# A kernel of pairwise dot products on one core: a ring of three loads in place of four, and a TensorE loop of six units in place of eight

## The chip, the core and the metric

The kernel runs on one core of a Trainium2 chip. A core has TensorE (PE, matrix products, with its weight loads shown as PEld), VectorE (DVE), ScalarE (ACT), GpSimd (POOL) and SyncE (SP), and 16 DMA engines that move data between the chip's main memory (HBM) and the on-chip memory SBUF. TensorE writes its results to a second on-chip memory, PSUM. The metric is the time of the whole kernel on the device in microseconds; lower is better.

## The reference

The input `x` has 16,384 samples of 32 features with 128 numbers each, in fp32. For each sample the output holds the dot products of all 496 pairs of different features:

```
dot = jnp.einsum('bnd,bmd->bnm', x, x)
iu, ju = jnp.triu_indices(N, k=1)
flat = dot[:, iu, ju]
```

So 268.4 MB are read and 32.5 MB are written.

## The kernel before

The input lies in HBM with the 128 numbers of a feature down the partitions. One column of `x` is one feature of one sample, so four samples make a tile of 128 columns. A matmul (line 95) takes 64 columns, two samples, both as weights and as moving operand, and gives a block of 64 x 64 in PSUM: the dot products within each sample, and those across the two, which are not used. A unit is 32 tiles, that is 64 such matmuls; a fp32 matmul of the program shows in the trace as two matmuls and two weight loads. There are 128 units. Two units share the two slots of `gram` in PSUM in turn.

For each unit VectorE does two transposes out of PSUM into `turned` (line 115), and ScalarE does four copies of 496 columns, which keep one of each pair, into `packed` (line 126). Fourteen units make a group, which SyncE stores with one DMA of 3.5 MB (line 151). The last two units go out by themselves (line 178).

A load brings two units, 4 MB, into one of four places of the ring `x` (line 163). There are 64 loads, all issued by SyncE, in order, in straight code. Load n takes the place of load n-4, so SyncE waits (`dots_ready`) until the matmuls of load n-4 are done; on the same queue stand the stores of the groups, which wait for ScalarE (`pairs_packed`). The last load comes in four DMAs of 1 MB with a semaphore each, so that its matmuls can begin when a quarter is there.

TensorE's program is a loop (`pe.Fori`, line 98) over 16 turns. Its body holds the four places of the ring one after the other, two units each, written out: 8 units, 512 matmuls of the program. Before a unit TensorE waits for the transposes of the unit two before it (`squares_turned`, line 86), before a load for `x_loaded`. VectorE and ScalarE have loops of their own (lines 107 and 134) with small bodies.

Of the kernel before, what the change touches and what calls it, by code (L numbers as in the profile page):

```python
# [12 lines left out]
MEMBERS = 2  # L13
# [20 lines left out]
UNITS_PER_LOAD = 2  # L34
LOADS = UNITS // UNITS_PER_LOAD
LOAD_COLS = UNITS_PER_LOAD * UNIT_COLS
LOAD_RING = 4
PARTS = 4
PART_COLS = LOAD_COLS // PARTS
TILES_PER_PART = PART_COLS // TILE_COLS  # L40
PE_TURN = LOAD_RING * UNITS_PER_LOAD


UNITS_PER_GROUP = 14
# [7 lines left out]
def pairwise_dots_kernel(nc: bass.Bass, x_dram: bass.AP, out: bass.AP, last_out: bass.AP):  # L52

    fp32 = mybir.dt.float32
    ctx = ExitStack()
    with ctx:  # L56
        def sem(name):
            return ctx.enter_context(nc.semaphore(name))

        x = ctx.enter_context(nc.sbuf_tensor("x", [DIM, LOAD_RING, LOAD_COLS], fp32))  # L60
        turned = ctx.enter_context(nc.sbuf_tensor("turned", [PARTITIONS, MEMBERS, SQUARE_DOTS], fp32))
        packed = ctx.enter_context(nc.sbuf_tensor("packed", [PARTITIONS, PACKS, UNITS_PER_GROUP, PAIRS], fp32))
        last = ctx.enter_context(nc.sbuf_tensor("last", [PARTITIONS, LAST_UNITS, PAIRS], fp32))
        gram = ctx.enter_context(nc.psum_tensor("gram", [PARTITIONS, SLOTS, UNIT_DOTS], fp32))

        x_loaded = [sem(f"x_loaded{b}") for b in range(LOAD_RING)]
        later_loaded = [sem(f"later_loaded{part}") for part in range(1, PARTS)]
        dots_ready = sem("dots_ready")  # L70


        squares_turned = sem("squares_turned")
        pairs_packed = sem("pairs_packed")

        stored = [sem(f"stored{b}") for b in range(PACKS)]
        last_stored = sem("last_stored")

        block = ctx.enter_context(nc.Block())

        @block.tensor
        def _(pe):
            def dots(b, unit, turn):
                slot = unit % SLOTS

                pe.wait_ge(squares_turned, (turn * PE_TURN + b * UNITS_PER_LOAD + unit + 1) * MEMBERS)
                for t in range(TILES_PER_UNIT):
                    part, other = divmod(unit * TILES_PER_UNIT + t, TILES_PER_PART)
                    if b == LOAD_RING - 1 and part > 0 and other == 0:
                        pe.wait_ge(later_loaded[part - 1], turn * 16 + 16)  # L90
                    for half in range(TILE_COLS // PAIR_COLS):
                        first = unit * UNIT_COLS + t * TILE_COLS + half * PAIR_COLS
                        cols = slice(first, first + PAIR_COLS)
                        own = gram[half * PAIR_COLS:(half + 1) * PAIR_COLS, slot, t * PAIR_COLS:(t + 1) * PAIR_COLS]
                        done = nc.tensor.matmul(own, x[:, b, cols], x[:, b, cols], start=True, stop=True)  # L95
                done.then_inc(dots_ready, 1)

            with pe.Fori(0, LOADS // LOAD_RING) as turn:
                for b in range(LOAD_RING):
                    pe.wait_ge(x_loaded[b], turn * 16 + 16)  # L100
                    for unit in range(UNITS_PER_LOAD):
                        dots(b, unit, turn)

        @block.vector
        def _(dve):
            dve.sem_inc(squares_turned, SLOTS * MEMBERS)
            with dve.Fori(0, UNITS // SLOTS) as turn:  # L107
                for slot in range(SLOTS):
                    dve.wait_ge(dots_ready, turn * SLOTS + slot + 1)
                    for m in range(MEMBERS):  # L110

                        dve.wait_ge(pairs_packed, (turn * SLOTS + slot) * MEMBERS + m + 1)  # L112
                        squares = gram[:, slot, :].rearrange("p (t m j) -> p m j t", m=MEMBERS, j=FEATS)[:, m]
                        rows = turned[:, m, :].rearrange("p (j i) -> p j i", i=FEATS)
                        nc.vector.transpose(rows, squares).then_inc(squares_turned, 1)  # L115

        @block.scalar
        def _(act):
            def pack(units, place):
                for m in range(MEMBERS):  # L120
                    act.wait_ge(squares_turned, (units + SLOTS) * MEMBERS + m + 1)
                    for s in range(m, SAMPLES_PER_TILE, MEMBERS):
                        rows = slice(s * FEATS, (s + 1) * FEATS)
                        after = turned[rows, m, 1:1 + RUNS * DIAGONAL].rearrange("p (j c) -> p j c", c=DIAGONAL)
                        to = place(rows).rearrange("p (j c) -> p j c", c=RUN)
                        done = nc.scalar.copy(to, after[:, :, 0:RUN])  # L126
                    done.then_inc(pairs_packed, 1)

            def pack_group(units, buffer):
                for n in range(UNITS_PER_GROUP):  # L130
                    pack(units + n, lambda rows: packed[rows, buffer, n, :])

            act.sem_inc(pairs_packed, MEMBERS)
            with act.Fori(0, GROUP_TURNS) as turn:
                for buffer in range(PACKS):
                    act.wait_ge(stored[buffer], turn * 16 + 16)
                    pack_group(turn * GROUP_TURN + buffer * UNITS_PER_GROUP, buffer)
            act.wait_ge(stored[0], GROUP_TURNS * 16 + 16)
            pack_group(GROUP_TURNS * GROUP_TURN, 0)
            for n in range(LAST_UNITS):  # L140
                pack(UNITS - LAST_UNITS + n, lambda rows: last[rows, n, :])

        @block.sync
        def _(sp):
            def wait_packed(units):
                sp.wait_ge(pairs_packed, (units + 1) * MEMBERS)

            def store(group):
                wait_packed((group + 1) * UNITS_PER_GROUP)
                buffer = group % PACKS  # L150
                sp.dma_start(out[group], packed[:, buffer, :, :].rearrange("p n c -> p (n c)")).then_inc(stored[buffer], 16)

            for b in range(PACKS):
                sp.sem_inc(stored[b], 16)  # L154
            group = 0
            for n in range(LOADS):
                b = n % LOAD_RING

                read = (n - LOAD_RING + 1) * UNITS_PER_LOAD
                if read > 0:  # L160
                    sp.wait_ge(dots_ready, read)
                if n < LOADS - 1:
                    sp.dma_start(x[:, b, :], x_dram[n]).then_inc(x_loaded[b], 16)
                    if b == LOAD_RING - 1:
                        for later in later_loaded:
                            sp.sem_inc(later, 16)
                else:
                    for part in range(PARTS):
                        cols = slice(part * PART_COLS, (part + 1) * PART_COLS)
                        loaded = later_loaded[part - 1] if part else x_loaded[b]  # L170
                        sp.dma_start(x[:, b, cols], x_dram[n, :, cols]).then_inc(loaded, 16)

                if read - UNITS_PER_LOAD >= (group + 1) * UNITS_PER_GROUP:
                    store(group)
                    group += 1
            store(GROUPS - 1)
            wait_packed(UNITS)
            sp.dma_start(last_out, last[:, :, :].rearrange("p n c -> p (n c)")).then_inc(last_stored, 16)
            for b in range(PACKS):
                sp.wait_ge(stored[b], (GROUPS + PACKS - 1 - b) // PACKS * 16 + 16)  # L180
            sp.wait_ge(last_stored, 16)
# [32 lines left out]
```

## Time and profile before

| | before |
|---|---|
| time, median of 3 runs | 856.39 us (856.38 to 861.53) |
| the profiled execution: time, span | 860.94 us, 859.2 us |
| PE busy | 564.2 us (66% of the span) |
| DVE busy, ACT busy | 304.7 us (35%), 326.1 us (38%) |
| moved by DMA | 303.56 MB, mean 353 GB/s |
| mean granted TensorE clock | 0.876 |

The span runs from the first to the last instruction of the program; the execution's time lies 1.7 us above it. Busy times are of instructions that compute; DMA share is the mean over the 16 DMA engines. An engine's idle time is put down to what released the instruction after it: a DMA, another engine, or "issue", where the profile shows nothing that the instruction waited for. Rows marked with a small q (SPq, PEldq) are instructions of an engine's sequencer: waits, register operations, branches and DMA issues.

### The profile page before, as it was taken

Reading aid. Unit: us, or ns where it says so; the run is one execution under the profiler, and the core shown is the slowest. Engines: PE = TensorE matmul, PEld = TensorE weight load, DVE = VectorE, ACT = ScalarE, POOL = GpSimd, SP = SyncE. Lnnn points to the kernel's source line nnn. Section 1 sums busy time; section 2 is a strip of 40 time slices with the busy share of each in tenths; the row PEclk is TensorE's granted clock in tenths of the full one; section 3 lists DMA queues with packets and bytes.
Section 4 is the critical chain, followed back from the end, with each engine's and each line's share of the span. In section 5 each row is a group of like instructions: output and inputs, shape, how many; then the busy total and the mean of one; then the engine's idle time right before and its main releaser. Section 6 shows DMA issues by size and latency. Waiting matters only on the chain.

```text
span 859.2 us, 34639 instructions
## 1 busy us (share of the span) xinstructions
PE 564.2 (66%) x16384; PEld 548.9 (64%) x16384; DVE 304.7 (35%) x256; ACT 326.1 (38%) x516; POOL 0.2 (0%) x4
## 2 busy tenths in 40 slices
PE   3565766666578674867647667584776747765495
PEld 3554666666567674767647667584776747765495
DVE  0332433433234342433324424253332433433344
ACT  0432433424334333434333434254243433434344
POOL 0000000000000000000000000000000000000000
PEclk9997979979798798997979979798897988979898
DMA  9997999969989699787996999979897997979924
GB/s 390 433 423 326 391 368 391 371 248 388 384 352 368 274 396 429 310 359 286 409 420 262 391 380 375 368 307 384 368 384 306 366 407 328 383 285 404 412 115 192
DMA packets 11249, 303.56 MB, mean 353 GB/s; under 512 B 1232, under 2 KB 1232, under 8 KB 1360
## 3 DMA queue, kind: packets, MB, share of 16 engines
q1 hardware_dynamic: 11088, 300.95, 86.0%
q8 instruction: 158, 2.59, 1.3%
q14 instruction: 3, 0.02, 0.0%
HBM read 268.44 MB, written 32.51 MB: 350 GB/s over the span
## 4 chain that ended last, share of the span: by engine, by line
PE 66%; issue 29%; DVE 2%; DMA 1%; DVEq 0%; ACT 0%; ACTq 0%; SPq 0%
PE gram L95 66%; DVE turned L115 2%; DMA x<-x_cols 1%; DVEq L107 0%; ACT last L126 0%; DVEq L112 0%; ACTq L56 0%; SPq L154 0%
## 5 line engine op out<-in xcount | busy, mean ns | idle before, releaser
L95 PE MATMUL gram<-x 128*64 128x64 f32 x16384 | 564.2, 236 | 285.1 <-issue 268.2
L95 PEld LDWEIGHTS gram<-x 128*64 128x64 f32 x16384 | 548.9, 151 | 300.3 <-issue 296.2
L126 ACT COPY packed<-turned 32x496 f32<-32x496 f32 x504 | 316.0, 627 | 523.6 <-DVE turned L115 517.6
L115 DVE STREAM_TRANSPOSE turned<-gram 128x1024 f32<-128x1024 f32 x256 | 304.7, 1228 | 547.1 <-PE gram L95 538.2
L126 ACT COPY last<-turned 32x496 f32<-32x496 f32 x8 | 5.0, 627 | 2.4 <-DVE turned L115 2.3
L126 ACT ACT_TABLE_LOAD x4 | 5.1, 1283 | 1.1 <-SPq L154 1.0
L190 POOL MEMSET const-bfloat16-1.0<- 128x1 bf16 x1 | 0.1, 103 | 0.0
L190 POOL MEMSET const-uint8-127<- 128x1 uint8 x1 | 0.1, 103 | 0.0
L190 POOL MEMSET const-float32-1.0<- 128x1 f32 x1 | 0.1, 100 | 0.0
L190 POOL MEMSET const-float32-0.0<- 128x1 f32 x1 | 0.1, 99 | 0.2 <-issue 0.2
## 6 DMA issues: line engine op xcount, KB each, us to landing
x<-x_cols SPq DMA_DIRECT2D x63, 4096.0 KB, 15.1
dots<-packed SPq DMA_DIRECT2D x9, 3472.0 KB, 23.3
x<-x_cols SPq DMA_DIRECT2D x4, 1024.0 KB, 11.3
last_dots<-last SPq DMA_DIRECT2D x1, 496.0 KB, 5.4
```

Of the source, the lines that this page charges most:

```text
L95: done = nc.tensor.matmul(own, x[:, b, cols], x[:, b, cols], start=True, stop=True)
L115: nc.vector.transpose(rows, squares).then_inc(squares_turned, 1)
L126: done = nc.scalar.copy(to, after[:, :, 0:RUN])
L190: nc = bacc.Bacc("TRN2", target_bir_lowering=False, num_devices=1)
```

## The change

The ring has three places in place of four. Load 0 now goes to the last place of the ring in four DMAs of 1 MB, each with a semaphore of its own, and its two units stand ahead of TensorE's loop. The other 63 loads are 21 turns of three, so that the loop's body holds 6 units. Load n from load 3 on takes the place of load n-3, and SyncE waits for that load's matmuls. The last load comes in four parts as before. VectorE's and ScalarE's code is the same.

```diff
-LOAD_RING = 4
+LOAD_RING = 3
 PE_TURN = LOAD_RING * UNITS_PER_LOAD
+PE_TURNS = (LOADS - 1) // LOAD_RING
...
-            def dots(b, unit, turn):
+
+            def dots(b, unit, before, wait_part):
                 slot = unit % SLOTS
 
-                pe.wait_ge(squares_turned, (turn * PE_TURN + b * UNITS_PER_LOAD + unit + 1) * MEMBERS)
+                pe.wait_ge(squares_turned, (before + unit + 1) * MEMBERS)
                 for t in range(TILES_PER_UNIT):
                     part, other = divmod(unit * TILES_PER_UNIT + t, TILES_PER_PART)
-                    if b == LOAD_RING - 1 and part > 0 and other == 0:
-                        pe.wait_ge(later_loaded[part - 1], turn * 16 + 16)
+                    if other == 0:
+                        wait_part(part)
...
-            with pe.Fori(0, LOADS // LOAD_RING) as turn:
+            for unit in range(UNITS_PER_LOAD):
+                dots(LOAD_RING - 1, unit, 0, lambda part: pe.wait_ge(first_loaded[part], 16))
+            with pe.Fori(0, PE_TURNS) as turn:
                 for b in range(LOAD_RING):
-                    pe.wait_ge(x_loaded[b], turn * 16 + 16)
+                    def wait_part(part):
+                        if part == 0:
+                            pe.wait_ge(x_loaded[b], turn * 16 + 16)
+                        elif b == LOAD_RING - 1:
+                            pe.wait_ge(later_loaded[part - 1], turn * 16 + 16)
+
                     for unit in range(UNITS_PER_LOAD):
-                        dots(b, unit, turn)
+                        dots(b, unit, turn * PE_TURN + UNITS_PER_LOAD + b * UNITS_PER_LOAD, wait_part)
...
+            def load_parts(n, b, loaded):
+                for part in range(PARTS):
+                    cols = slice(part * PART_COLS, (part + 1) * PART_COLS)
+                    sp.dma_start(x[:, b, cols], x_dram[n, :, cols]).then_inc(loaded[part], 16)
+
+            load_parts(0, LOAD_RING - 1, first_loaded)
             group = 0
-            for n in range(LOADS):
-                b = n % LOAD_RING
+            for n in range(1, LOADS):
+                b = (n - 1) % LOAD_RING
```

On PE, the head of the program before: the jump into TensorE's code, the loop's head (L98), the wait of the first unit (an ISA row) and its 64 matmuls. The loop's body has eight such blocks of 64.

```order
L81 UNCONDITIONAL_BRANCH
L98 UNCONDITIONAL_BRANCH
L98 ISA
L86 ISA
L95 MATMUL gram<-x 64x64 x64
```

And on PE now, where the loop's head is L103; after it stand six blocks of 64.

```order
L83 UNCONDITIONAL_BRANCH
L98 MATMUL gram<-x 64x64 x128
L103 UNCONDITIONAL_BRANCH
L103 ISA
L107 ISA
L98 MATMUL gram<-x 64x64 x64
```

The 128 matmuls of load 0 have moved ahead of the loop, and two blocks have left its body.

On SP, the head of the queue before, with what its DMAs wait for:

```order
L143 UNCONDITIONAL_BRANCH [waits barrier_Pool_Activation_PE_DVE_SP_release]
L163 DMA x<-x_cols 128x8192 x4
L163 DMA x<-x_cols 128x8192 [waits dots_ready] x8
L151 DMA dots<-packed 128x6944 [waits pairs_packed]
L163 DMA x<-x_cols 128x8192 [waits dots_ready] x7
```

And on SP now:

```order
L153 UNCONDITIONAL_BRANCH [waits barrier_Pool_Activation_PE_DVE_SP_release]
L168 DMA x<-x_cols 128x2048 x4
L179 DMA x<-x_cols 128x8192 x2
L179 DMA x<-x_cols 128x8192 [waits dots_ready] x8
L161 DMA dots<-packed 128x6944 [waits pairs_packed]
L179 DMA x<-x_cols 128x8192 [waits dots_ready] x7
```

Before the first wait stand now three loads' worth of data (four parts and two loads) in place of four, and the first store stands behind 11 loads in place of 12.

## Rows read from the trace of the kernel before

**Rows 1.** The page, the span in 40 slices of 21.5 us, in tenths.

```profile
PE   3565766666578674867647667584776747765495
...
PEclk9997979979798798997979979798897988979898
DMA  9997999969989699787996999979897997979924
GB/s 390 433 423 326 391 368 391 371 248 388 384 352 368 274 396 429 310 359 286 409 420 262 391 380 375 368 307 384 368 384 306 366 407 328 383 285 404 412 115 192
```

**Rows 2.** All waits of TensorE: us in total, times, longest.

```profile
PE gram L95 <- issue: 268.2, 107, 7.6
PE gram L95 <- DMA x<-x_cols: 13.4, 1, 13.4
PE gram L95 <- DVE turned L115: 3.5, 1, 3.5
```

**Rows 3.** Waits of SyncE's queue.

```profile
SPq L163 <- PE gram L95: 763.9, 59, 21.7
```

**Rows 4.** Timeline of PE: start, us, what; in brackets the idle time before.

```profile
13.44 8.66 PE L95 MATMUL gram<-x 128*64 128x64 f32 x221 [13.44 <-DMA x<-x_cols]
23.40 3.95 PE L95 MATMUL gram<-x 128*64 128x64 f32 x128 [1.30 <-issue]
29.54 3.95 PE L95 MATMUL gram<-x 128*64 128x64 f32 x127 [2.19 <-issue]
36.47 3.95 PE L95 MATMUL gram<-x 128*64 128x64 f32 x128 [2.98 <-issue]
...
63.13 1.38 PE L95 MATMUL gram<-x 128*64 128x64 f32 x38 [2.88 <-issue]
71.33 5.05 PE L95 MATMUL gram<-x 128*64 128x64 f32 x94 [6.82 <-issue]
77.39 3.94 PE L95 MATMUL gram<-x 128*64 128x64 f32 x127 [1.02 <-issue]
83.99 7.68 PE L95 MATMUL gram<-x 128*64 128x64 f32 x255 [2.66 <-issue]
```

**Rows 5.** Instructions of PE's loop head, line 98: durations in ns, min/median/max.

```profile
L98 PEldq FUSED_REGOPS  x16: 50/50/53, 0.9 to 815.2; - x16
L98 PEldq ALU_OP  x16: 36/36/42, 63.7 to 848.5; - x16
L98 PEldq COMPARE_BRANCH  x16: 83/6836/8031, 63.8 to 848.6; - x16
```

**Rows 6.** The same of VectorE's loop head, line 107.

```profile
L107 DVEq COMPARE_BRANCH  x64: 50/56/56, 25.0 to 849.7; - x64
```

**Rows 7.** The same of ScalarE's loop head, line 134.

```profile
L134 ACTq COMPARE_BRANCH  x4: 40/45/45, 203.6 to 758.1; - x4
```

**Rows 8.** The page, DMA queues: packets, MB, share of 16 engines.

```profile
q1 hardware_dynamic: 11088, 300.95, 86.0%
q8 instruction: 158, 2.59, 1.3%
```

**Rows 9.** DMA queues from 13.4 to 63 us, the loop's first turn.

```profile
q8 instruction: 7, 0.11, 0.9%
```

**Rows 10.** DMA queues from 64 to 118 us, the second turn.

```profile
q8 instruction: 10, 0.16, 1.4%
```

**Rows 11.** Stretches: busy us (instructions) by engine, granted clock, DMA share, GB/s.

```profile
23.00:64.00 41.00, 24.57 (x795) 23.73 (x795) 14.28 (x12) 15.39 (x25) 0.00 (x0) 1.00 1.01 431
64.00:80.00 16.00, 8.16 (x198) 7.89 (x196) 3.59 (x4) 2.50 (x4) 0.00 (x0) 0.68 0.99 419
82.00:86.00 4.00, 2.01 (x69) 2.00 (x70) 0.61 (x1) 0.62 (x1) 0.00 (x0) 1.00 0.08 31
...
2.00:80.00 78.00, 41.39 (x1206) 40.21 (x1208) 20.26 (x18) 20.37 (x33) 0.00 (x0) 0.93 1.00 425
820.00:849.00 29.00, 27.79 (x942) 27.52 (x939) 16.67 (x14) 17.07 (x28) 0.00 (x0) 1.00 0.19 78
```

**Rows 12.** Timeline of the end, all engines.

```profile
825.63 23.66 PE L95 MATMUL gram<-x 128*64 128x64 f32 x803 [0.75 <-issue]
...
838.23 2.38 DVE L115 STREAM_TRANSPOSE turned<-gram 128x1024 f32<-128x1024 f32 x2 [1.35 <-PE gram L95]
...
841.96 2.38 DVE L115 STREAM_TRANSPOSE turned<-gram 128x1024 f32<-128x1024 f32 x2 [1.35 <-PE gram L95]
...
845.84 0.34 SPq L151 DMA_DIRECT2D dots<-packed  x1
846.98 2.56 ACT L126 COPY last<-turned 32x496 f32<-32x496 f32 x4 [1.17 <-DVE turned L115]
```

**Rows 13.** Loads and their time from issue to landing, line 163, us.

```profile
DMA to landing us min/median/max: 12.4/15.1/41.7
```

**Rows 14.** The page, DMA issues: count, KB each, median us to landing.

```profile
dots<-packed SPq DMA_DIRECT2D x9, 3472.0 KB, 23.3
x<-x_cols SPq DMA_DIRECT2D x4, 1024.0 KB, 11.3
last_dots<-last SPq DMA_DIRECT2D x1, 496.0 KB, 5.4
```

More of the change, by code:

```diff
@@ L64, in pairwise_dots_kernel @@
         gram = ctx.enter_context(nc.psum_tensor("gram", [PARTITIONS, SLOTS, UNIT_DOTS], fp32))
+        first_loaded = [sem(f"first_loaded{part}") for part in range(PARTS)]
         x_loaded = [sem(f"x_loaded{b}") for b in range(LOAD_RING)]
@@ L167, in _ @@
                 else:
[L168 to L171, printed above, removed]
+                    load_parts(n, b, [x_loaded[b]] + later_loaded)
                 if read - UNITS_PER_LOAD >= (group + 1) * UNITS_PER_GROUP:
```

## The prediction

> **What bounds the kernel now.** I read the slices first. PE is busy at six or seven tenths, DMA at nine, and the rate swings between 433 and 248 GB/s: two resources take turns, and neither is full [rows 1]. Then the waits. TensorE waited for data once, 13.4 us before its first matmul, and for VectorE 3.5 us; the other 268.2 us of its idle time, in 107 pieces, have no releaser [rows 2]. SyncE on its side waits for TensorE, 763.9 us, nearly the whole span [rows 3]: loaded data lies ready, and what sets the pace is TensorE in its gaps without a name.
>
> The timeline tells what they are. TensorE runs about 128 matmuls, stops for 1.3 to 3 us, and runs 128 again [rows 4]; 128 matmuls with their weight loads are 256 instructions. At the end of a turn it stops for 6.8 us, and the loop's branch itself is the slow instruction: 6.8 us in the median [rows 5], where VectorE's and ScalarE's branches take 56 and 45 ns [rows 6, 7]. And queue 8 moves instructions: 158 packets, 2.59 MB, so 16 KB each [rows 8], seven in the first turn and ten in the second [rows 9, 10]. 7 + 15 x 10 + 1 is 158, so every turn fetches the loop's code again. I count 1,024 matmuls, 1,024 weight loads and some 12 others in a turn, 2,060 instructions or 8.05 pieces of 256; with a start inside a piece (94 matmuls after the branch, 38 before it [rows 4]) that is nine pieces, and the tenth packet I read as the piece behind the loop, fetched ahead. So TensorE waits for its own code, one piece per 128 matmuls.
>
> Why the wait is long: the code comes through the DMA engines that carry the loads. Where these are full (share 1.00 from 2 to 80 us) each piece costs its stop; when the ring was full and they ran dry (0.08 from 82 to 86 us), 255 matmuls ran in one piece [rows 4, 11]. With DMA at 0.19 from 820 us on, 803 matmuls ran without a stop, a unit every 3.73 us (841.96 - 838.23) [rows 11, 12]. So the loads slow the code, the code slows TensorE, and TensorE, by freeing the ring late, stops the loads.
>
> **The change part by part.**
>
> *The loop of six units.* It has 1,536 matmuls and weight loads and about a dozen others, 6.05 pieces. The two units ahead of it are two more whole pieces, so the loop starts where it started before within a piece: seven pieces, eight with the one fetched behind it. Whether these stay on chip from turn to turn is what decides, and no row shows the size of the place. Its bounds from rows: it holds two pieces at least (the one that runs and the next), and nine at most, since ten gave not one hit in 15 turns [rows 10]. At eight or nine all fetches after the first turn end; below, none does. Code that is still there is not fetched again: the small loops show it [rows 6, 7]. I take eight, as the nearest to the row that shows a miss: of 2, 4 and 8 it is the one that this loop just overran. The row against it: TensorE sat idle until 13.4 us, and yet only two pieces were there when it began, the third came late [rows 4]. That shows how far it reads ahead, not how much it keeps.
>
> The Trainium skill has a rule for each side, both in "Runtime: NRT & Kernel Launch", Instruction fetch mechanics. TensorE's instruction memory is 128 KiB, 2,048 instructions, refilled in blocks of 16 KiB; by that the sum below holds. But the same section says that a taken branch to a target outside the current two pages must fetch it; by that the second case holds. Rows 8 agree on the block; no run here shows the capacity.
>
> *If the fetches end, what is late next?* TensorE needs 2 x 3.73 = 7.5 us per load [rows 12]. A load takes 4.19 MB at 425 to 431 GB/s, 9.7 to 9.9 us [rows 11], so the transfers become the bound and TensorE waits some 2.3 us for each load. VectorE (2.38 us per unit) and ScalarE (2.56 us) fit into the 3.73 us [rows 12].
>
> *The ring of three.* When load n lands, TensorE takes 7.5 us for it and then frees its place for load n+3; by then load n+1 has some 2 us to go and n+2 stands complete in the queue. SyncE's issue thus comes 12 us before the queue is empty: no cost. That cover would go if TensorE took over 19 us per load; at its lower clock (94 matmuls in 5.05 us after the branch [rows 4], 54 ns each, 6.9 us a unit) it takes 13.7. A store on the same queue waits for a unit two before the one that freed the load, so for nothing that is late.
>
> *The first load in parts.* Three more issues of some 0.4 us lie beside the first part's transfer. TensorE can begin near 4 us, not 13.4, but load 1 lands at 12.4 + 9.7 = 22 us all the same [rows 13], against a third unit that began near 24.5 us before: 2 us at most while TensorE sets the pace, and nothing where transfers do, since the stream starts at the same time.
>
> *Sum.* Queue 1 moves 300.95 MB [rows 8]. Behind the last load come one store of 3.56 MB and the last of 0.51 MB [rows 14], so 296.9 MB go before it. Lower bound of the rate 419, upper 431 GB/s [rows 11]; I take 428, since these stretches still held fetches: 694 us (689 to 709). Start 2 us, landing 1.5. The tail: the last store is issued as soon as unit 126 is packed, which is 7.5 + 3.8 us after load 62 lands and so 1 to 2 us after the last load; from that issue to the end it took 859.2 - 845.8 = 13.4 us [rows 12], so 15 us. 2 + 694 + 1.5 + 15 = 712.5, and 1.7 us outside the span: **714 us**. The profiled execution lies 4.5 us above the median shown, which I don't add or take off, as the pace is another. **715 us**, 700 to 745 with the rate's bounds, the median's 4.5 us, and up to 4% of handoffs in which the queue runs dry.
>
> **The rivals.**
>
> *The code is still fetched in every turn, and the shorter loop pays the branch more often (slower).* 20 back branches in place of 15. Price of one: 6.8 us [rows 5], and 94 matmuls at 54 ns in place of 31, 2.2 us more [rows 4]. Upper bound 5 x 9 = 45 us; lower bound zero, since a slower TensorE leaves the DMA engines idle more, and then pieces come without a stop [rows 4, 11]. 861 - 2 + 0 to 45: 859 to 904, in terms of the median 854 to 900, and half of it, **876 us**. It decides if fewer than eight pieces are kept. For it: two pieces at the start. Chance 0.37: 0.29 slower by over 1%, 0.07 within 1%, 0.01 faster.
>
> *The fetches end, but the transfers leave gaps.* With waits of 2.3 us per load the granted clock may fall as it did around the branch (0.68 from 64 to 80 us [rows 11]); a load with one unit slow takes 10.6 us, two 13.7, and two slow in most loads would make TensorE the bound again. Between 64 x 10.6 = 680 (hidden) and 64 x 13.7 + 15 = 892, and with 694 / 64 = 10.9 us of transfers per load, stores included, a third of the loads slow gives about 64 x (2 x 10.9 + 13.7) / 3 = 757, with the tail **770 us**. Against it: stops of 2.2 to 3 us left the clock at 1.00 (23 to 64 us [rows 11]). Chance 0.09.
>
> *The transfers can't go faster than they do.* Held near the mean, 300.95 MB at some 358 GB/s are 841 us, with start and tail 858: no change. The Trainium skill, "DMA: Bandwidth & Descriptors", Specifications, gives about 358 GB/s as the limit of HBM for one core. But 425 GB/s over 78 us [rows 11] speak against it. Chance 0.01.
>
> **How the numbers follow.** Forecast 715 us, chance 0.53, with a range of its own of 700 to 745. About 1% is what a measurement here tells from no change. Faster: 0.53 + 0.09 + 0.01 = 0.63; same: 0.07 + 0.01 = 0.08; slower 0.29. Between 703 and 880 lie nearly all of the forecast, the two middle cases, and a little over half of the slower one: 0.5 + 0.1 + 0.2, so 0.8.
>
> **What would show it.** Right: queue 8 falls from 158 packets to about ten, all in the first 65 us; the branch at the loop's head takes under 0.1 us in the median; TensorE's waits change their releaser from "issue" to the loads, some 2 us each, 60 times; DMA stands at nine tenths in nearly every slice at 420 GB/s or more. Wrong: 150 packets or more and 20 slow branches (the first rival); or no packets, but a granted clock below 0.8 and SyncE still waiting for TensorE with an empty queue (the second).

## The result, and the profile after

The changed kernel takes 722.0 us (median of 4 runs, 721.64 to 723.44) against 856.72 us: a ratio of 0.842 with a 95% interval of 0.839 to 0.845. The profiled execution took 721.64 us, its span 719.8 us. The forecast was 715 us.

The slices come first. They answer to [rows 1]: DMA stands at nine tenths up to the last two slices, and from the sixth slice to the 38th the rate stays between 405 and 436 GB/s, most of the time at 425 or more.

```profile
PE   5569887588848873988567893887388857778385
...
PEclk9799999799979997899879997999799987999698
DMA  9999999999999999999999999999999999999975
GB/s 378 435 396 412 433 426 416 432 435 430 430 431 435 430 430 436 428 432 429 433 432 432 435 429 435 426 433 427 432 413 433 405 428 417 426 423 414 435 319 231
```

The queues answer to [rows 8]: the same bytes on queue 1, and 8 packets of code in place of 158.

```profile
q1 hardware_dynamic: 11520, 300.95, 98.1%
q8 instruction: 8, 0.13, 0.1%
```

The loop's branch, now line 103, answers to [rows 5]: 208 ns in the median, where it was 6,836 (durations in ns, min/median/max).

```profile
L103 PEldq COMPARE_BRANCH  x21: 76/208/246, 60.7 to 711.0; - x21
```

TensorE's waits answer to [rows 2] (us in total, times, longest). The idle time without a releaser has gone from 268.2 to 11.7 us, all of it in the first 60 us, and 172.4 us of waiting for loads have come in its place: TensorE follows the transfers now.

```profile
PE gram L98 <- DMA x<-x_cols: 172.4, 54, 11.6
...
PE gram L98 <- issue: 11.7, 5, 3.6
```

The timeline of PE shows both regimes (start, us, what, and in brackets the idle time before), and answers to [rows 4]. Up to 60 us the code comes for the first time and TensorE stops between pieces; from 59.95 us 807 matmuls run in one piece to catch up; then a load is 256 matmuls, in 7.7 us or, where the granted clock was lower for a part of it, in about 9.2 (0.82 over the load at 86.08 us, 1.00 over the one behind it), mostly behind a wait of some 2 us.

```profile
34.43 3.89 PE L98 MATMUL gram<-x 128*64 128x64 f32 x127 [1.39 <-issue]
41.48 3.95 PE L98 MATMUL gram<-x 128*64 128x64 f32 x128 [3.15 <-issue]
49.02 9.17 PE L98 MATMUL gram<-x 128*64 128x64 f32 x254 [3.59 <-issue]
59.95 24.19 PE L98 MATMUL gram<-x 128*64 128x64 f32 x807 [1.76 <-issue]
86.08 9.23 PE L98 MATMUL gram<-x 128*64 128x64 f32 x256 [1.94 <-DMA x<-x_cols]
...
105.60 7.68 PE L98 MATMUL gram<-x 128*64 128x64 f32 x256 [2.03 <-DMA x<-x_cols]
115.92 7.68 PE L98 MATMUL gram<-x 128*64 128x64 f32 x256 [2.63 <-DMA x<-x_cols]
```

### The profile page after: what moved, and what is told of

It is laid out like the page before. It is cut to its first block, busy times and chain, and to the rows that moved or that the text cites. A ratio compares the mean times of both kernels' runs of the same rounds, so it can differ in the third digit from the quotient of the medians.

```text
span 719.8 us, 34719 instructions
## 1 busy us (share of the span) xinstructions
PE 527.2 (73%) x16384; PEld 519.7 (72%) x16384; DVE 304.7 (42%) x256; ACT 326.7 (45%) x516; POOL 0.2 (0%) x4
## 4 chain that ended last, share of the span: by engine, by line
DMA 68%; PE 29%; issue 2%; SPq 0%; ACT 0%; DVE 0%; ACTq 0%; DVEq 0%
DMA x<-x_cols 68%; PE gram L98 29%; SPq L168 0%; ACT last L136 0%; DVE turned L125 0%; ACTq L57 0%; DVEq L122 0%; SPq L164 0%
## 5 line engine op out<-in xcount | busy, mean ns | idle before, releaser
L98 PE MATMUL gram<-x 128*64 128x64 f32 x16384 | 527.2, 230 | 184.5 <-DMA x<-x_cols 172.4
L98 PEld LDWEIGHTS gram<-x 128*64 128x64 f32 x16384 | 519.7, 146 | 191.8 <-issue 88.7
```

## The experiments

The theory: TensorE keeps eight pieces of 16 KB of code, the one fetched behind the loop among them; the changed loop needs eight, the one before needed ten, and without the fetches the transfers set the pace. The rivals: that the ring of three or the first load's parts bring the gain; that the size of the body counts, not where it lies; that more than eight pieces are kept.

### Same ring, long loop: `body18`

```diff
+BODY_LOADS = 3 * LOAD_RING
-                for b in range(LOAD_RING):
+                for place in range(BODY_LOADS):
+                    around, b = divmod(place, LOAD_RING)
...
-                            pe.wait_ge(x_loaded[b], turn * 16 + 16)
+                            pe.wait_ge(x_loaded[b], turn * 48 + around * 16 + 16)
```

> The ring of three and the first load in four parts stay as in the changed kernel, but the loop's body is written out three times: 7 turns of nine loads, 18 units. Theory (the code kept on chip is the whole gain): code is fetched for every unit again, 128 or so packets, only 6 slow branches in place of 15, so faster than the kernel before by at most 9 x 9 = 80 us less what the queue's feedback takes: 790 to 850, about 815. Rival (the ring of three or the first load's parts bring the gain): 722 us.

Measured: 817.9 us (ratio 0.955 of before, 0.950 to 0.960). The queue of code and the branch:

```profile
q8 instruction: 140, 2.29, 1.1%
...
L104 PEldq COMPARE_BRANCH  x7: 83/5457/7923, 135.2 to 810.9; - x7
```

140 packets are about one per unit: the code is fetched again although ring, loads and first parts are those of the changed kernel. So 96 of the 135 us hang on the loop's length. The other 39 us against the kernel before go with 6 slow branches in place of 15 (and a ring of three, which this run doesn't separate).

### First load in one piece: `first_whole`, with `after_again`

```diff
-            load_parts(0, LOAD_RING - 1, first_loaded)
+            sp.dma_start(x[:, LOAD_RING - 1, :], x_dram[0]).then_inc(first_loaded[0], 16)
+            for later in first_loaded[1:]:
+                sp.sem_inc(later, 16)
```

> The changed kernel with load 0 in one DMA of 4 MB in place of four of 1 MB; its two units stay ahead of the loop. Theory (the transfers set the pace and their stream starts at the same time): the changed kernel's time within 0.5%. Rival (TensorE's early start is part of the gain): TensorE begins at 13.4 us in place of 5.7 us, up to 8 us more, 730.

> The changed kernel itself, for comparison on the same chip: 722 us within 0.5%.

Measured in one series: 722.0 us (721.4 to 724.1) with the load whole, 722.9 us (721.0 to 725.2) for the changed kernel itself. The parts bring nothing that can be told from the spread of the runs.

### How much code is kept: `pad32`, `pad64`, `shift32`

A repeated matmul writes the same result to the same place; it adds four instructions and some 60 ns of TensorE's time (3.73 us for the 64 of a unit [rows 12]). `pad32` and `pad64` add them inside the loop, `shift32` has those of `pad32` and as many once ahead of it.

```diff
                         done = nc.tensor.matmul(own, x[:, b, cols], x[:, b, cols], start=True, stop=True)
+                        if 2 * t + half < again:
+                            done = nc.tensor.matmul(own, x[:, b, cols], x[:, b, cols], start=True, stop=True)
```

> The changed kernel, but in each turn the first 32 matmuls of the loop's first unit are issued twice (same operands, same result): 128 more instructions, a body of some 1,676. By my count the loop still ends inside its seventh piece (end near piece 8.8), so eight pieces with the one behind it. If the capacity is counted in pieces and is eight: time as the changed kernel, 722 us within 1%, queue 8 at 8 packets, TensorE's extra 1.9 us per turn hidden behind its waits for loads. If any growth of the body cost time by itself (TensorE as the bound): 21 x 1.9 = 40 us more, 762.

> As before but all 64 matmuls of that unit are issued twice: 256 more instructions, a body of some 1,804, still under 2,048. The loop now covers eight pieces, nine with the one fetched behind it. Theory that eight pieces are kept, the one fetched ahead included: all code is fetched again in every turn, some 9 packets x 20 turns + 8 = 190, slow branches of 6 to 7 us, time 860 to 900. Rival that what counts is the body's size up to 2,048 instructions (or a capacity of nine pieces): 8 or 9 packets in all, and 722 us within 1%, since the extra 3.7 us per turn lie in waits of three times 2 us.

> The loop's body of the run with 32 repeated matmuls, unchanged (some 1,676 instructions), but another 32 repeated matmuls stand ahead of the loop, so that it starts 128 instructions later, at 0.76 of a piece, and covers eight pieces in place of seven, nine with the one fetched behind it. Theory (what counts is the number of 16 KB pieces, by place): all code is fetched again each turn, about 190 packets, a branch of 5 to 6 us, 880 to 930 us. Rival (what counts is the size of the body): 8 packets and 726 us as with the 32 alone.

| | instructions in the body | pieces of the loop, with the one behind | packets of code | branch, median ns | us |
|---|---|---|---|---|---|
| changed kernel | 1,548 | 7, 8 | 8 | 208 | 722.0 |
| pad32 | some 1,676 | 7, 8 | 8 | 208 | 725.7 |
| shift32 | some 1,676 | 8, 9 | 189 | 5,017 | 967.2 |
| pad64 | some 1,804 | 8, 9 | 189 | 5,517 | 952.6 |

The rows behind `pad32` (the queue and the branch):

```profile
q8 instruction: 8, 0.13, 0.1%
...
L105 PEldq COMPARE_BRANCH  x21: 76/208/242, 61.4 to 712.7; - x21
```

The rows behind the last two lines, `pad64` first (the queue, the branch, TensorE's waits), then `shift32`:

```profile
q8 instruction: 189, 3.10, 1.4%
...
L105 PEldq COMPARE_BRANCH  x21: 83/5517/9078, 61.7 to 935.9; - x21
...
PE gram L98 <- issue: 254.6, 101, 8.7
```

```profile
q8 instruction: 189, 3.10, 1.4%
...
L105 PEldq COMPARE_BRANCH  x21: 83/5017/7902, 62.8 to 956.4; - x21
...
PE gram L98 <- issue: 311.1, 106, 7.5
```

`pad32` and `shift32` have the same loop, instruction for instruction; it only begins half a piece later. 189 is 9 + 20 x 9: all eight pieces and the one behind, in every turn. So it is the number of pieces by place that counts, and nine are too many. Both slow times lie above what was expected (860 to 900, and 880 to 930). Why `shift32`, with less work a turn, is the slower one is open; its mean granted clock was 0.815 against 0.859.

### Six instructions too far: `shift40`, `shift46`

The loop is the changed kernel's; 40 or 46 matmuls are repeated once, ahead of it (`0 if unit else 46`).

> The changed kernel's loop, untouched (1,548 instructions a turn, counted in its trace), but 40 of the 64 matmuls of the first unit ahead of the loop are issued twice, once in the whole run: the loop starts 160 instructions later, near place 226 of 256 in its first piece, and ends near place 1,774 of 1,792, still inside its seventh piece. Theory: 8 packets of code, 722 us within 1%.

> The same with 46 in place of 40 matmuls, 24 instructions more, once: the loop starts near place 250 and ends near 1,798, six instructions into an eighth piece; with the one fetched behind it nine. Theory (eight pieces are kept, by place): some 190 packets, a slow branch in each turn, and a time of 870 to 950 us; this is also the price of the first rival with TensorE's work unchanged, forecast there at 876. Rival (the size of the body counts, or nine pieces are kept): 722 us.

Measured: 721.1 us (719.1 to 724.7) with 40; 779.6 us (764.4 to 786.1) with 46. 24 instructions that run once cost 58 us by the medians, and 43 us in the profiled execution of `shift46`, the fastest of its four (764.4 us). The queue and the branch of `shift40`:

```profile
q8 instruction: 8, 0.13, 0.1%
...
L105 PEldq COMPARE_BRANCH  x21: 76/208/246, 60.1 to 711.1; - x21
```

But `shift46` was expected at 870 or more. Its queue, its branch and its PE timeline show why it is not there:

```profile
q8 instruction: 62, 1.02, 0.6%
...
L105 PEldq COMPARE_BRANCH  x21: 83/227/8582, 61.9 to 753.3; - x21
...
104.58 7.68 PE L98 MATMUL gram<-x 128*64 128x64 f32 x256 [2.02 <-DMA x<-x_cols]
120.47 0.36 PE L98 MATMUL gram<-x 128*64 128x64 f32 x1 [8.20 <-issue]
125.99 6.50 PE L98 MATMUL gram<-x 128*64 128x64 f32 x127 [5.16 <-issue]
...
163.85 22.84 PE L98 MATMUL gram<-x 128*64 128x64 f32 x768 [0.29 <-issue]
```

62 is 8 + 6 x 9: six of the 20 later turns fetched all their code (one begins near 112 us, TensorE's one matmul and stop of 5 us), the others none; the turn behind it has 768 matmuls in one piece. The queue in two windows of that turn, 113 to 117 us and 117 to 163 us:

```profile
q8 instruction: 1, 0.02, 1.4%
```

```profile
q8 instruction: 8, 0.13, 1.1%
```

The first packet goes while the branch waits, the other eight over the turn that follows, and none from 163 to 228 us. So eight loop pieces do stay from turn to turn, and I read the single packet as the ninth piece, fetched ahead, which throws them out. With the branch six instructions into the eighth piece, by my count, that fetch happened in some turns only (before the slow branches, the third, sixth, tenth, 14th, 17th and 20th, and never twice in a row); with the loop's end 0.3 of a piece into it (`pad64`, `shift32`) in all. What decides it in a given turn was not tried, and the number of such turns in the slower executions is not known.

### How deep the ring must be: `ring2`

```diff
-LOAD_RING = 4
+LOAD_RING = 2
```

> The kernel before with a ring of two loads: body of 4 units, 32 turns, no first load in parts. The body (some 1,030 instructions) stays on chip: 6 to 8 packets. By the margin worked out for three (the issue comes 12 us before the queue is empty), with two it comes some 2 us before, less the 1 to 2 us from issue to first packet: the queue just holds or just runs dry. Theory: 720 to 760 us, with the DMA share a little below that of three. If a ring of two starves the queue outright (no overlap of the issue and the transfer before it): 7.5 + 9.8 + 1.5 us per load in the worst case, over 900. If TensorE's code were still fetched: 32 turns with a slow branch, over 870.

Measured: 788.4 us (787.5 to 789.6), 4 packets of code. That is faster than the kernel before with half its ring, and 66 us behind the ring of three; expected were 720 to 760. The queue's share from 300 to 600 us, the ring of two first, then the changed kernel:

```profile
q1 hardware_dynamic: 4016, 115.00, 92.4%
```

```profile
q1 hardware_dynamic: 4505, 128.49, 100.1%
```

And three loads of the ring of two on PE, the last two in one piece:

```profile
200.53 10.30 PE L95 MATMUL gram<-x 128*64 128x64 f32 x256 [5.81 <-DMA x<-x_cols]
218.70 17.41 PE L95 MATMUL gram<-x 128*64 128x64 f32 x512 [7.87 <-DMA x<-x_cols]
```

The cover of 2 us does not bear a load that takes 10.3 us in place of 7.5. After longer waits TensorE ran slower (mean granted clock 0.861, the changed kernel's 0.900), frees its place later, and the queue runs dry. This chain is read from the rows; no run shows what a ring of two takes with the clock held up. The expectation had named a queue that just holds or just runs dry; it ran dry, and the cost was put too low.

### Where the last 7 us are: `nostore` and `tail`

The changed kernel's DMA from 680 to 720 us, one column per us: after 698 us the rate falls, and from 700 us it is 16 to 33 GB/s for some 6 us, about a sixteenth of 430. One engine is still at work on the last load: 15 of the 16 have landed it by 701.1 us, the last one at 706.2.

```profile
DMA  8999997878999999993200000000099999999650
GB/s 360 426 524 524 393 393 328 254 295 352 393 410 451 410 418 426 442 401 164 115 33 25 33 25 25 16 0 0 0 444 444 444 444 444 444 444 444 282 226 0
```

Worked out from the landings of each load on the 16 engines: the last one is 1.6 us behind the median in the first 55 us and 2.6 to 3 us behind it from 65 us on, before the first store (95.7 us). It stays at 2.8 us through the first two stores and is later after most of the others (3.6, 5.6, 7.0, 7.9, 8.1), falling back by up to 1.4 us between them; for load 62 it is 8.1 us. TensorE waits for the last engine: of load 62 the median landing is at 688.3 us, the last at 696.4, and its matmuls begin at 696.51.

```diff
-                    store(group)
+                    wait_packed((group + 1) * UNITS_PER_GROUP)
+                    sp.sem_inc(stored[group % PACKS], 16)
```

> The changed kernel without the stores of the first eight groups (their DMAs are left out, ScalarE is released at once); the ninth group and the last two units are stored as before. It asks where the last load's late landing comes from: in the changed kernel 15 of the 16 DMA engines end the last load near 701 us, one 5 us later, and that one's lag behind the others seems to grow by 1 to 2 us with each store. If the stores make the lag: 8 x 8.2 = 66 us less for their bytes and some 4 us more, near 652 us, with no stretch of one lone engine before the last store. If they don't: 656 us, and the lone stretch of 5 us stays.

This run leaves out the stores of the first eight groups, so it does less than the kernel has to. Measured: 644.8 us (643.3 to 646.1). The lag stays at 2.2 us from 75 us to the last load, and the lone stretch is gone (600 to 644 us, 1.1 us a column; the last store follows after the gap):

```profile
DMA  9988999999899997999999994100099999996900
GB/s 417 417 387 387 447 477 447 447 447 477 387 417 387 417 417 328 410 417 410 439 395 454 410 432 186 74 7 0 0 404 404 404 404 404 404 556 289 415 11 0
```

So the stores make the lag grow beyond 2.2 us. The gain of 77 us is the 66 us of their bytes and 11 more, over the 4 expected. The lag is 5 to 6 of these; some 4 more are the rate, by an estimate from the stretch from 100 to 600 us: 432 GB/s against 429 of the changed kernel with the same share of 1.00, over the 268.4 MB of the loads. Why one engine loses time to a store is open.

`tail` works on the end itself:

```diff
-                if n < LOADS - 1:
+                if n < LOADS - 2:
...
-            store(GROUPS - 1)
+            wait_packed(early)
+            sp.dma_start(out[GROUPS - 1, :, :cut], own[:, :cut]).then_inc(stored[(GROUPS - 1) % PACKS], 16)
+            wait_packed(UNITS - LAST_UNITS)
+            sp.dma_start(out[GROUPS - 1, :, cut:], own[:, cut:]).then_inc(early_stored, 16)
```

> The changed kernel with load 62 also in four parts with semaphores of their own, and the last group's store in two: ten units as soon as they are packed, four after unit 126. Theory (the end hangs on the last loads' slowest DMA engine and on the 15 us of TensorE behind load 62): TensorE begins load 62 some 2 us earlier and ends 1.9 us after the last part, near 708 us, the two last stores no longer queue behind 3.5 MB: 716 to 719 us, 3 to 6 us less than the changed kernel. Rival (the end is set by the transfers, which are the same bytes): no change within 0.3%.

Measured: 719.9 us (719.2 to 721.0) against 722.9 us (721.0 to 725.2) of the changed kernel in the same series; against the kernel before 0.839 (0.837 to 0.842). The intervals of the two ratios overlap, the single times do not. In its PE timeline TensorE goes through the last three loads without a stop, and is done at 710.4 us:

```profile
687.74 22.62 PE L99 MATMUL gram<-x 128*64 128x64 f32 x768 [0.44 <-DMA x<-x_cols]
```

In the changed kernel it waited for load 62, and was done at 711.7 us:

```profile
696.51 15.15 PE L98 MATMUL gram<-x 128*64 128x64 f32 x512 [2.19 <-DMA x<-x_cols]
...
708.21 0.34 SPq L161 DMA_DIRECT2D dots<-packed  x1
```

The gain of 3 us is at the low end of what was expected, since the lone engine's last part still comes late (708.0 us). `tail` has the lowest median of the versions that store the whole output.

## Why the prediction was right

**What bounds the kernel** was read rightly: the idle time without a name was code. `body18`, `pad64` and `shift32` bring it back with the rest of the change in place. That each piece is slow because it stands behind the loads on the same engines is argued from [rows 4, 11]; no run took the loads away.

**The capacity** was the step that no row showed: the rows left anything from two to nine, and eight was a guess, which came out. It is eight: `pad32`, `shift40` and `shift32` bound it from both sides, and `shift46` fits with the piece fetched ahead counting as one. The Trainium skill, "Runtime: NRT & Kernel Launch", Instruction fetch mechanics, gives TensorE 128 KiB in blocks of 16 KiB; eight pieces agree with that. Its rule of a window of two pages does not hold for TensorE here: the branch goes back from the loop's seventh piece to its first in 208 ns, and nothing is fetched. The sign named beforehand, a branch under 0.1 us in the median, did not come: it took 0.208. It is the 8 packets that show the fetches gone.

**What is late next**: the transfers, as forecast. Stretches of the changed kernel (busy us by engine, clock, DMA share, GB/s), to be held against [rows 11]:

```profile
23.00:64.00 41.00, 30.00 (x864) 29.55 (x866) 14.28 (x12) 13.77 (x22) 0.00 (x0) 0.88 0.99 412
...
100.00:685.00 585.00, 429.92 (x13388) 423.98 (x13385) 249.57 (x210) 265.92 (x421) 0.00 (x0) 0.89 1.00 428
```

428 GB/s over 585 us is the rate that was taken. TensorE's waits were put at 2.3 us, 60 times; most are near 2 us, and with those of 10 to 12 us behind most stores they are 54 with a mean of 3.2 us.

**The ring of three** costs nothing at a share of 1.00, and **the first load's parts** bring nothing, both as said.

**The sum** came to 714 us, the profiled execution took 721.6: the landing of the last load was mis-sized. 2 + 694 + 1.5 put it at 697.5 us, and it came near 706 us; 1 to 2 us went in the first turn (412 GB/s while code was still fetched), 5 to 6 to the lone engine, the rest is not told apart. The last group's store was issued at 708.2 us, some 9 us later than reckoned; from there to the end it took 11.6 us in place of 13.4. 9 - 1.8 is the difference.

**The rivals.** The second and third fell with the share of 1.00 and the 428 GB/s. Of the second, the premise came true in part: the granted clock was 0.89 from 100 to 685 us, and many loads took TensorE some 9.2 us behind a wait of 2 us. That stops of 2.2 to 3 us had left the clock at 1.00 did not carry over; what kept the second from happening is that even 9.2 us lie under the 10.9 us of transfers per load. The third was priced at 358 GB/s, where the mean before was 353. The first, that all code is fetched again, did not happen, but the runs bear on its price, by an estimate that takes off the added matmuls in full: `pad64` less 21 x 3.73 us is 874 us, `shift32` less 21 x 1.9 us is 927 us, both with a loop one piece longer than the rival's. 876 us was the low end of that; the end of its bounds, 900, was too low.

## What to carry to other kernels

Where an engine stands idle and no wait explains it, look for packets of code in the DMA queues, and count them per turn of the loop; a loop's branch that takes microseconds says the same. The loop must fit with the piece that is fetched behind it, by where it lies and not by its size alone, so leave room: here 24 instructions ahead of the loop cost 58 us by the medians. A ring needs only as many places as keep the queue from running dry, at the slower clock too: three did, two did not.

## What the runs showed of the hardware that was not expected

- With a loop of eight pieces and a ninth behind it, TensorE fetched all of them again in every turn (189 packets against 8), but only in six turns of 20 where the branch stood, by count, six instructions into the eighth piece (62 packets).
- A branch back over code that was there took 208 ns on TensorE, against 45 and 56 ns on ScalarE and VectorE [rows 6, 7].
- With the queue never empty, the last of the 16 DMA engines fell further behind with the stores, from 2.8 to 8 us, and made up at most 1.4 us of it; without the stores it stayed at 2.2 us. In `ring2`, whose queue ran dry, it was 0.2 to 1 us behind from 155 us on, stores included.
